# Token-choice experts: the second expert's gates are widened once the first's have landed, and the rests of the weight stacks are made one unit later

## The chip, the cores and the metric

The kernel runs on all eight cores of one Trainium2 chip. Every core works on 4 of the 32 batch entries, by itself, with copies of all weights; no data goes between the cores. The time is in device microseconds of the slowest core. The engines are TensorE (PE, with its weight loads as PEld), VectorE (DVE), ScalarE (ACT), GpSimd (POOL) and SyncE (SP), which issues the DMAs.

## The reference

The model is a macaron of two layers over x of 32 x 256 tokens of width 128. The part that matters here is the second layer's expert block, which is computed twice:

```python
def _L1_ffn_ref(x, shared_up, shared_down, routed_up, routed_down, router_w):
    shared_out = _expert(x, shared_up[0], shared_down[0])
    probs = jax.nn.softmax(jnp.einsum('bsh,he->bse', x, router_w), axis=-1)
    top_k_prob, top_k_idx = jax.lax.top_k(probs, 2)
    onehot = jax.nn.one_hot(top_k_idx, 8, dtype=x.dtype)
    gates = jnp.einsum('bsk,bske->bse', top_k_prob, onehot)
    for e in range(8):
        routed_out = routed_out + gates[..., e:e + 1] * _expert(x, routed_up[e], routed_down[e])
    return shared_out + routed_out + x
...
x = x + 0.5 * _L0_ffn_ref(_layernorm(x), ...)
x = x + _L0_attn_ref(_layernorm(x), ...)
x = x + 0.5 * _L0_ffn_ref(_layernorm(x), ...)
x = x + 0.5 * _L1_ffn_ref(_layernorm(x), ...)
x = x + _L1_attn_ref(_layernorm(x), ...)
x = x + 0.5 * _L1_ffn_ref(_layernorm(x), ...)
```

An expert is `gelu(x @ up) @ down` with 128 x 512 and 512 x 128 weights. All eight experts are computed for all tokens; a token's gate is its probability for its two best experts and zero for the others.

## The kernel before

The six lines of the model are six stages: a (expert choice), b (attention), c (expert choice), d (token choice), ec and em (attention with its MLP), f (token choice). Stages d and f are the function `token_choice`, with `first_time` true in d.

**Units.** A core's 1024 tokens are two halves of 512 columns. The nine experts (expert 0 is the shared one, then the eight routed ones) times two halves give 18 units m = 0 to 17; expert e = m // 2, half i = m % 2. The names below are those of the code:
- up(m), on TensorE: 12 matmuls into `ps_h`, in two halves of six. Numbers are split into a rounded part and a rest, so each product is three matmuls (lines 259 to 261): rounded by rounded, by the rest of the weights (`wl`, in the trace `k_stack_lo`), and the rest of the tokens by rounded weights.
- gelu(m), on ScalarE (line 432): `ps_h` to `h`, in two halves.
- The gating of unit m, `apply_gate`, on VectorE (line 487), for m of 2 and more: `h` times the expert's gate, which lies widened to all 128 partitions in `wide` (the trace calls its two buffers `d_gates_wide` and `d_xT`).
- The rounding of h, `round_h`, on ScalarE (line 442), makes hh(m); `rest_of_h` on VectorE (lines 494 and 496) makes hl(m).
- down(m), on TensorE: 12 matmuls into `ps_y`, which wait for hl(m).

**The order on the engines** is written out by hand as loops over m. TensorE runs up(m), then down(m-1). ScalarE runs the rounding of unit m-1, gelu(m), and at even m the rounding of the next stack. VectorE runs hl(m-1), then the gating of unit m. Engines wait for each other through counting semaphores, each engine in its own order.

**Weight stacks.** Expert k's weights, up and down, are stack k. Only stage d makes them; stage f uses them again. SyncE loads the raw stack (`load_stack`, lines 265 to 270) into one of two buffers, so load k waits for the rest of stack k-2 (semaphore `s_wl`). ScalarE rounds stack k at the end of unit 2k-2 (`round_weights`, line 425). VectorE makes its rest (`rest_of_weights`, line 477, stacks 2 to 8), in the same unit 2k-2, behind that unit's gating. In up(2k) TensorE waits for it, by this line in `up`:

```python
                if first_time and i == 0:
                    pe.wait_ge(S["s_wl"], e + 1)
```

**The gates.** They are known after unit 1. TensorE turns them, ScalarE stores them to `gT`, SyncE writes them to memory (`gate_rows`, line 326) and reads each expert's row back to all 128 partitions (`widen_gates`, line 321), 256 KB for each half. There are two buffers, so the row of routed expert r waits for the gating of expert r-2 (line 319). SyncE's loop, r = 0 to 7, puts the stack loads and the loads for stage ec between.

Of the kernel before, what the change touches and what calls it, by code (L numbers as in the profile page):

```python
# [27 lines left out]
UNITS = TILES // UT  # L28
# [130 lines left out]
def layernorm_stats(dve, T, st, tmp, s_stats, s_var, ts=slice(0, TILES), earlier=0):  # L159

    x, mean = T["x"], T["mean"]
    for t in range(TILES)[ts]:
        ins = dve.bn_stats(st[:, t, :], x[:, t, :])
    ins.then_inc(s_stats, 1)
    dve.wait_ge(s_stats, earlier + 1)
    chain = Chain(dve, s_var, 3 * earlier)

    dve.tensor_tensor(mean[:, ts], st[:, ts, 1], st[:, ts, 4], ALU.add)
    dve.tensor_tensor(tmp[:, 0, ts], st[:, ts, 1], st[:, ts, 4], ALU.subtract)
    chain(dve.tensor_tensor(tmp[:, 1, ts], st[:, ts, 2], st[:, ts, 5], ALU.add))  # L170
    dve.tensor_scalar(mean[:, ts], mean[:, ts], 0.5, None, ALU.mult)
    dve.scalar_tensor_tensor(tmp[:, 0, ts], tmp[:, 0, ts], 0.25, tmp[:, 0, ts], ALU.mult, ALU.mult)
    chain(dve.tensor_scalar(tmp[:, 1, ts], tmp[:, 1, ts], 1.0 / D, EPS, ALU.mult, ALU.add))
    chain(dve.tensor_tensor(tmp[:, 1, ts], tmp[:, 1, ts], tmp[:, 0, ts], ALU.add))
# [20 lines left out]
def top2_gates(dve, chain, act_sems, nc, T, n, gate, s_gates):  # L195

    lg, prio = T["logits"], T["prio"]
    red = n.sb("red", [P, 2, TILES])
    left, key, hot = (n.sb(k, [P, TILES, E]) for k in ("left", "key", "hot"))
    softmax_experts(chain, (*act_sems, dve), nc, T, red)  # L200
    for place in range(2):
        among = left if place else lg
        chain(dve.tensor_reduce(red[:, 0, :], among[:, :, :], AX.X, ALU.max))
        chain(dve.tensor_tensor(key[:, :, :], among[:, :, :], bcast(red[:, 0, :], E), ALU.is_equal))

        chain(dve.tensor_tensor(key[:, :, :], key[:, :, :], prio[:, :].unsqueeze(1).to_broadcast([P, TILES, E]), ALU.mult))
        chain(dve.tensor_reduce(red[:, 1, :], key[:, :, :], AX.X, ALU.max))
        chain(dve.tensor_tensor(hot[:, :, :], key[:, :, :], bcast(red[:, 1, :], E), ALU.is_equal))

        chain(dve.scalar_tensor_tensor(left[:, :, :], hot[:, :, :], -2.0, among[:, :, :], ALU.mult, ALU.add))  # L210
    chain(dve.tensor_scalar(key[:, :, :], left[:, :, :], 0.0, 0.5, ALU.is_lt, ALU.mult))
    dve.tensor_tensor(gate, key[:, :, :], lg[:, :, :], ALU.mult).then_inc(s_gates, 1)
# [51 lines left out]
def load_stack(sp, S, k):  # L264

    if k >= 2:
        sp.wait_ge(S["s_wl"], k - 1)
    raw, done = S["raw"][k % 2], S["s_raw"][k % 2]
    sp.dma_start(raw[:, 0, :], S["weights"][k][0]).then_inc(done, 16)
    sp.dma_start(raw[:, 1, :].rearrange("p (c d) -> p c d", c=FC), S["weights"][k][1]).then_inc(done, 16)  # L270


def token_choice(nc, tag, T, router, S, gate_rows, first_time, pool_late=None, loads=(), store=None, known=0):
# [4 lines left out]
    NE = E + 1  # L278
# [3 lines left out]
    with ExitStack() as ctx:  # L282
# [20 lines left out]
        s_turn, s_gT, s_wide = n.sem("gates_turned"), n.sem("gates_stored"), [[n.sem(f"gates_wide{b}{i}") for i in range(UNITS)] for b in range(2)]  # L303
# [6 lines left out]
        def tiles(u):  # L310
            return slice(u * UT, (u + 1) * UT)

        @block.sync
        def _(sp):
            def widen_gates(r):

                if r >= 2:
                    sp.wait_ge(s_gated[0], UNITS * (r - 1))
                    sp.wait_ge(s_gated[1], UNITS * (r - 1))
                for i in range(UNITS):  # L320
                    sp.dma_start(wide[r % 2][:, i, :], gate_rows[r:r + 1, i * UW:(i + 1) * UW].to_broadcast([P, UW])).then_inc(s_wide[r % 2][i], 16)

            if first_time:
                load_stack(sp, S, 2)
            sp.wait_ge(s_gT, UNITS)
            sp.dma_start(gate_rows[:, :], gT[:, :, :].rearrange("e u w -> e (u w)")).then_inc(s_rows, 16)
            sp.wait_ge(s_rows, 16)
            for r in range(E):
                if first_time and 2 <= r and r + 2 < NE:
                    load_stack(sp, S, r + 2)  # L330
                widen_gates(r)
                if first_time and r == 1:
                    load_stack(sp, S, 3)

                for dst, src, done in loads[4 * (r - 2):4 * (r - 1)] if r >= 2 else ():
                    sp.dma_start(dst, src).then_inc(done, 16)
            if store is not None:

                for i in range(UNITS):
                    sp.wait_ge(s_added, i + 1)  # L340
                    sp.dma_start(store[0][:, tiles(i), :], x[:, tiles(i), :]).then_inc(store[1], 16)
                sp.wait_ge(store[1], 16 * UNITS)
# [130 lines left out]
        @block.vector  # L473
        def _(dve):
            def rest_of_weights(k, parts):
                dve.wait_ge(S["s_wh"], k + 1)
                ins = dve.tensor_tensor(wl[k][:, parts, :], S["raw"][k % 2][:, parts, :], wh[k][:, parts, :].bitcast(F32), ALU.subtract)
                if parts.stop == 2:
                    ins.then_inc(S["s_wl"], 1)

            def apply_gate(m):
                r, i = divmod(m - SHARED, UNITS)
                dve.wait_ge(s_wide[r % 2][i], 16 * (r // 2 + 1))
                for half in range(2):
                    dve.wait_ge(s_gelu[half], m + 1)
                    part = h[m % 2][:, HALVES[half], :]
                    dve.tensor_tensor(part, part, wide[r % 2][:, i, :].unsqueeze(1).to_broadcast([P, FC // 2, UW]), ALU.mult).then_inc(s_gated[half], 1)  # L487

            def rest_of_h(m):
                for half in range(2):  # L490
                    dve.wait_ge(s_hi[half], m + 1)
                    dst, src, rounded = (t[m % 2][:, HALVES[half], :] for t in (hl, h, hh))
                    if m < SHARED:
                        dve.scalar_tensor_tensor(dst, src, 0.5, rounded.bitcast(F32), ALU.mult, ALU.subtract).then_inc(s_lo[half], 1)
                    else:
                        dve.tensor_tensor(dst, src, rounded.bitcast(F32), ALU.subtract).then_inc(s_lo[half], 1)  # L496

            for u in range(known, UNITS):
                layernorm_stats(dve, T, st, tmp, s_stats, s_var, tiles(u), u - known)
            for u in range(UNITS):  # L500
                if u >= known:
                    dve.wait_ge(s_rstd, u - known + 1)
                for t in range(u * UT, (u + 1) * UT):
                    ins = dve.tensor_scalar(xn[:, t, :], x[:, t, :], mean[:, t:t + 1], rstd[:, t:t + 1], ALU.subtract, ALU.mult)
                ins.then_inc(s_xn, 1)
            if first_time:
                rest_of_weights(1, slice(0, 1))
            for u in range(UNITS):
                dve.wait_ge(s_xh, u + 1)
                cols = slice(u * UW, (u + 1) * UW)  # L510
                dve.tensor_tensor(xl[:, cols], ps_g[:, u, :], xh[:, cols].bitcast(F32), ALU.subtract).then_inc(s_xl, 1)
            chain = Chain(dve, s_c)
            dve.wait_ge(s_lgc, UNITS)
            top2_gates(dve, chain, (s_in, s_out), nc, T, n, gates[:, :, :], s_gates)
            for m in range(NU + 1):
                if m >= 1:
                    rest_of_h(m - 1)
                if first_time and m == 1:
                    rest_of_weights(1, slice(1, 2))
                if SHARED <= m < NU:  # L520
                    apply_gate(m)
                if first_time and m % 2 == 0 and 2 <= m // 2 + 1 < NE:
                    rest_of_weights(m // 2 + 1, slice(0, 2))
                if m == SHARED + 1:
                    dve.wait_ge(s_xn, UNITS)
                    dve.scalar_tensor_tensor(x[:, :, :], xn[:, :, :], 0.5, x[:, :, :], ALU.mult, ALU.add)
            for i in range(UNITS):
                dve.wait_ge(s_back, i + 1)
                ts = slice(i * UT, (i + 1) * UT)
                dve.tensor_tensor(x[:, ts, :], ps_g[:, i, :].rearrange("p (t d) -> p t d", d=D), x[:, ts, :], ALU.add).then_inc(s_added, 1)  # L530
# [1391 lines left out]
```

## Time and profile before

| | |
|---|---|
| median of 3 runs | 634.36 us (633.9 to 634.38) |
| the profiled execution, its own time | 634.0 us |
| its span, first to last instruction, slowest core | 632.1 us (the cores: 626.0 to 632.1) |
| busy, slowest core | TensorE 555.3, VectorE 461.7, ScalarE 371.7, GpSimd 155.7 us |
| stage d, core 7 | 255 to 374 us of the span |
| stage f, core 7 | from about 514 us to the end |

A matmul's busy time overlaps that of the next: one of 128 x 512 is listed with about 0.39 us, and a new one starts every 0.23 us. So the pace of TensorE is read from starts, not from durations. A row of the timeline gives the start, the length, engine, line, operation, output and inputs, the number of merged instructions, and in brackets the engine's idle time ahead of it with what ended it. The trace is of core 7 unless a group says another core.

### The profile page before, as it was taken

How to read it: one execution, taken by the hardware profiler on the slowest of the kernel's cores; microseconds unless marked ns; L12 is line 12 of the kernel's file. 1: busy time of each engine (PE TensorE's matmuls, PEld its weight loads, DVE VectorE, ACT ScalarE, POOL GpSimd, SP SyncE). 2: the span in 40 equal slices, each digit the busy share in tenths (PEclk: the TensorE clock that was granted, in tenths of full speed). 3: DMA queues.
4: the chain of work that ended last, by engine and by line, in shares of the span. 5: the costliest groups of instructions: out<-in, count | busy, mean ns of one | idle time of the engine just before them, and what ended most of it. 6: DMA issues, size and time to landing. Idle time of an engine off the chain costs nothing. (4 is left out here: it accounts for less than half of the span.)

```text
span 632.1 us, 10024 instructions; the slowest of 8 cores (626.0 to 632.1 us)
## 1 busy us (share of the span) xinstructions
PE 555.3 (88%) x3544; PEld 459.1 (73%) x3544; DVE 461.7 (73%) x1122; ACT 371.7 (59%) x560; POOL 155.7 (25%) x146
## 2 busy tenths in 40 slices
PE   4399987999857998889999987999997959999996
PEld 3298866777636998667888856888876847888884
DVE  3859857777547386869999967676873476988885
ACT  2269525777622575577787834666654318777774
POOL 4686854010042344100000865101000120000000
PEclk9989969999976799798999999999999979999999
DMA  7421201111000000145633000100100001111111
GB/s 181 123 67 39 63 2 33 26 27 36 1 0 1 1 2 2 33 103 137 130 84 111 20 0 17 35 18 22 31 2 1 1 1 52 52 59 41 33 35 34
DMA packets 27943, 26.18 MB, mean 41 GB/s; under 512 B 4095, under 2 KB 21139, under 8 KB 27894
## 3 DMA queue, kind: packets, MB, share of 16 engines
q1 hardware_dynamic: 27894, 25.54, 15.1%
q8 instruction: 29, 0.48, 0.3%
q14 instruction: 20, 0.16, 0.1%
HBM read 21.27 MB, written 0.59 MB: 35 GB/s over the span
## 5 line engine op out<-in xcount | busy, mean ns | idle before, releaser
L668 DVE CUSTOM_DVE_ANT_0 ec_sums<-ec_ps_s,k_within 128x256 f32<-128x256 f32 x128 | 48.3, 421 | 20.9 <-PE ec_ps_s L849 20.4
L1035 ACT ACTIVATE ec_pT<-ec_ps_t 128x512 f32<-128x512 f32 x64 | 38.2, 599 | 31.3 <-PE ec_ps_t L871 30.3
L662 DVE TENSOR_REDUCE b_mx<-b_ps_s 128x2 f32<-128x512 f32 x64 | 43.2, 687 | 18.1 <-PE b_ps_s L849 18.0
L1035 ACT ACTIVATE b_pT<-b_ps_t 128x512 f32<-128x512 f32 x64 | 37.9, 598 | 20.7 <-PE b_ps_t L862 20.0
L432 ACT ACTIVATE f_h<-f_ps_h 128x1024 f32<-128x1024 f32 x36 | 36.8, 1028 | 17.9 <-PE f_ps_h L261 17.9
L432 ACT ACTIVATE d_h<-d_ps_h 128x1024 f32<-128x1024 f32 x36 | 36.6, 1027 | 15.4 <-PE d_ps_h L261 15.4
L442 ACT ACTIVATE d_hh<-d_h 128x1024 fp32r<-128x1024 f32 x36 | 37.2, 1057 | 7.1 <-DVE d_h L487 7.0
L442 ACT ACTIVATE f_hh<-f_h 128x1024 fp32r<-128x1024 f32 x36 | 38.0, 1062 | 5.0 <-DVE f_h L487 4.8
L862 PE MATMUL b_ps_t<-b_qm,b_kz 128*128 128x256 f32 x128 | 36.0, 317 | 3.5 <-DVE b_qm L676 2.2
L496 DVE TENSOR_TENSOR f_hl<-f_h,f_hh 128x1024 fp32r<-128x1024 f32 x32 | 38.8, 1222 | 0.1
L496 DVE TENSOR_TENSOR d_hl<-d_h,d_hh 128x1024 fp32r<-128x1024 f32 x32 | 37.9, 1221 | 0.3
L862 PE MATMUL ec_ps_t<-ec_qm,ec_kz 128*128 128x256 f32 x128 | 36.4, 315 | 1.3 <-DVE ec_qm L676 0.9
L849 PE MATMUL b_ps_s<-b_kz,b_qs 128*128 128x256 f32 x128 | 32.3, 286 | 3.0 <-DMA b_kz<-b_ks 2.0
L849 PE MATMUL ec_ps_s<-ec_kz,ec_qs 128*128 128x256 f32 x128 | 32.4, 286 | 2.6 <-DMA ec_kz<-ec_ks 1.5
L862 PEld LDWEIGHTS b_ps_t<-b_qm,b_kz 128*128 128x128 f32 x128 | 23.1, 188 | 13.0 <-ACT b_pT L1035 6.6
L259 PE MATMUL d_ps_y<-d_hh,k_stack_hi 128*128 128x512 f32 x72 | 29.1, 404 | 3.6 <-DVE d_hl L496 3.6
L1378 POOL TENSOR_SCALAR a_spread<-k_time,a_tg_sum 65x256 fp32r<-65x256 f32 x16 | 29.8, 1876 | 6.5 <-PE a_ps_o L1683 5.1
L862 PEld LDWEIGHTS ec_ps_t<-ec_qm,ec_kz 128*128 128x128 f32 x128 | 23.4, 189 | 8.8 <-ACT ec_pT L1035 5.6
L259 PE MATMUL d_ps_h<-d_xh,k_stack_hi 128*128 128x512 f32 x72 | 29.0, 402 | 0.6 <-ACT d_h L432 0.6
L259 PE MATMUL f_ps_h<-f_xh,k_stack_hi 128*128 128x512 f32 x72 | 28.7, 399 | 0.6 <-ACT f_h L432 0.6
L259 PE MATMUL f_ps_y<-f_hh,k_stack_hi 128*128 128x512 f32 x72 | 28.6, 397 | 0.7 <-DVE f_hl L496 0.7
L261 PE MATMUL d_ps_y<-d_hl,k_stack_hi 128*128 128x512 f32 x72 | 28.9, 401 | 0.0
(545 smaller groups left out, 1726.8 us busy)
## 6 DMA issues: line engine op xcount, KB each, us to landing
k_rawstack<-in_L_ffn_w SPq DMA_DIRECT2D x12, 256.0 KB, 3.5
k_rawstack<-in_L_ffn_routed_up SPq DMA_DIRECT2D x8, 256.0 KB, 2.8
k_rawstack<-in_L_ffn_routed_down SPq DMA_DIRECT2D x8, 256.0 KB, 3.2
d_gates_wide<-gate_rows SPq DMA_DIRECT2D x8, 256.0 KB, 5.2
d_xT<-gate_rows SPq DMA_DIRECT2D x8, 256.0 KB, 3.7
f_gates_wide<-gate_rows SPq DMA_DIRECT2D x8, 256.0 KB, 3.5
f_xT<-gate_rows SPq DMA_DIRECT2D x8, 256.0 KB, 3.4
b_kz<-b_ks SPq DMA_DIRECT2D x28, 64.0 KB, 2.0
```

Of the source, the lines that this page charges most:

```text
L259: pe.matmul(out, wa[cols], ma, start=first, stop=False)
L261: return pe.matmul(out, wa[cols], mb, start=False, stop=last)
L432: act.activation(h[m % 2][:, HALVES[half], :], ps_h[:, HALVES[half], :], ACT.Gelu).then_inc(s_gelu[half], 1)
L442: act.activation(hh[m % 2][:, HALVES[half], :], h[m % 2][:, HALVES[half], :], ACT.Copy, scale=0.5 if m < SHARED else 1.0).then_inc(s_hi[ha ...
L496: dve.tensor_tensor(dst, src, rounded.bitcast(F32), ALU.subtract).then_inc(s_lo[half], 1)
L662: ins = dve.tensor_reduce(mx[:, u, :], ps_s[:, head % 2, :, :], AX.X, ALU.max)
L668: ins = dve.tensor_tensor_reduce(sums[:, head % 2, c, :], ps_s[:, head % 2, c, :], dist["within"][:, c, :], 1.0, LOWEST, ALU.add, ALU.max, ...
L849: ins = pe.matmul(ps_s[:, head % 2, c, :], qs[n % 2][:, g, c * P:(c + 1) * P], kz[n % 3][:, g, h, :], start=True, stop=True)
L862: ins = pe.matmul(ps_t[:, head % 2, c, :], kz[n % 3][:, g, h, c * P:(c + 1) * P], qm[n % 2][:, g, :], start=c == 0 or dist is None, stop=d ...
L1035: act.activation(pT[:, head % (QUADS * HG), :, :], ps_t[:, head % 2, :, :], ACT.Exp, scale=SM_SCALE).then_inc(sem["probs"], 1)
L1378: ins = eng.tensor_scalar(spread[:, e % RING, b, :], T["time"][:, :], tg_sum[:, 0, k:k + 1], None, ALU.is_equal)
```

## The change

SyncE waits, in stages d and f, until both transfers of the first routed expert's gates have landed before it issues those of the second. And VectorE makes the rest of stack k in unit 2k-1 instead of unit 2k-2, so stack 2 in unit 3, stack 8 in unit 15. ScalarE's rounding of the stacks stays where it was. All of the diff:

```diff
@@ -328,6 +328,10 @@
             for r in range(E):
                 if first_time and 2 <= r and r + 2 < NE:
                     load_stack(sp, S, r + 2)
+                if r == 1:
+
+                    for i in range(UNITS):
+                        sp.wait_ge(s_wide[0][i], 16)
                 widen_gates(r)
                 if first_time and r == 1:
                     load_stack(sp, S, 3)
@@ -519,7 +523,7 @@
                     rest_of_weights(1, slice(1, 2))
                 if SHARED <= m < NU:
                     apply_gate(m)
-                if first_time and m % 2 == 0 and 2 <= m // 2 + 1 < NE:
+                if first_time and m % 2 == 1 and 2 <= m // 2 + 1 < NE:
                     rest_of_weights(m // 2 + 1, slice(0, 2))
                 if m == SHARED + 1:
                     dve.wait_ge(s_xn, UNITS)
```

VectorE in stage d, from hl(1) to the gating of unit 5, as the program before has it (`d_h0` and `d_h1` are h of even and odd units, `k_stack_lo2` is the rest of stack 2, x2 the two halves):

```order
L494 SCALAR_TENSOR_TENSOR d_hl1<-d_h1,d_hh1 128x1024 x2
L487 TENSOR_TENSOR d_h0<-d_h0,d_gates_wide 128x1024 x2
L477 TENSOR_TENSOR k_stack_lo2<-k_rawstack0,k_stack_hi2 128x1024
L496 TENSOR_TENSOR d_hl0<-d_h0,d_hh0 128x1024 x2
L487 TENSOR_TENSOR d_h1<-d_h1,d_gates_wide 128x1024 x2
L526 SCALAR_TENSOR_TENSOR k_x<-d_xn,k_x 128x1024
L496 TENSOR_TENSOR d_hl1<-d_h1,d_hh1 128x1024 x2
L487 TENSOR_TENSOR d_h0<-d_h0,d_xT 128x1024 x2
L477 TENSOR_TENSOR k_stack_lo3<-k_rawstack1,k_stack_hi3 128x1024
L496 TENSOR_TENSOR d_hl0<-d_h0,d_hh0 128x1024 x2
L487 TENSOR_TENSOR d_h1<-d_h1,d_xT 128x1024 x2
```

The same stretch of VectorE in the changed program, whose lines stand four further on:

```order
L498 SCALAR_TENSOR_TENSOR d_hl1<-d_h1,d_hh1 128x1024 x2
L491 TENSOR_TENSOR d_h0<-d_h0,d_gates_wide 128x1024 x2
L500 TENSOR_TENSOR d_hl0<-d_h0,d_hh0 128x1024 x2
L491 TENSOR_TENSOR d_h1<-d_h1,d_gates_wide 128x1024 x2
L481 TENSOR_TENSOR k_stack_lo2<-k_rawstack0,k_stack_hi2 128x1024
L530 SCALAR_TENSOR_TENSOR k_x<-d_xn,k_x 128x1024
L500 TENSOR_TENSOR d_hl1<-d_h1,d_hh1 128x1024 x2
L491 TENSOR_TENSOR d_h0<-d_h0,d_xT 128x1024 x2
L500 TENSOR_TENSOR d_hl0<-d_h0,d_hh0 128x1024 x2
L491 TENSOR_TENSOR d_h1<-d_h1,d_xT 128x1024 x2
L481 TENSOR_TENSOR k_stack_lo3<-k_rawstack1,k_stack_hi3 128x1024
```

The rest of a stack went from behind an even unit's gating to behind the next odd unit's, past one hl and one gating; TensorE's order is the same in both.

SyncE in stage d after the change, from the write of the gates on (a semaphore is printed with the name that it had in an earlier stage: `a_rows_turned` and `a_probs` are here the landings of the first expert's two transfers):

```order
L326 DMA gate_rows<-d_gT 8x1024 [waits a_exp_done]
L321 DMA d_gates_wide<-gate_rows 128x512 [waits a_rounds]
L321 DMA d_gates_wide<-gate_rows 128x512
L321 DMA d_xT<-gate_rows 128x512 [waits a_rows_turned,a_probs]
L321 DMA d_xT<-gate_rows 128x512
L269 DMA k_rawstack<-in_L_ffn_routed_up 128x512 [waits k_stack_lo]
L270 DMA k_rawstack<-in_L_ffn_routed_down 128x4x128
```

Nothing is reordered here; the second expert's two transfers and the load of stack 3 stand behind a wait that was not there before.

## Rows read from the trace of the kernel before

**Rows 1.** The page, busy time of each engine.
```profile
PE 555.3 (88%) x3544; PEld 459.1 (73%) x3544; DVE 461.7 (73%) x1122; ACT 371.7 (59%) x560; POOL 155.7 (25%) x146
```

**Rows 2.** The cores: the two slowest.
```profile
core 0: 632.1 us, clock 0.953
...
core 7: 632.1 us, clock 0.954
```

**Rows 3.** Waits, 253 to 380 us (waiting line, releaser, us in total, times, longest).
```profile
DVE d_h L487 <- DMA d_gates_wide<-gate_rows: 4.6, 1, 4.6
```

**Rows 4.** Timeline, core 7, hl(2), down(2) and the head of up(4).
```profile
283.92 2.36 DVE L496 TENSOR_TENSOR d_hl<-d_h,d_hh 128x1024 fp32r<-128x1024 f32 x2
...
285.20 0.50 PE L259 MATMUL d_ps_y<-d_hh,k_stack_hi 128*128 128x512 f32 x1 [2.88 <-DVE d_hl L496]
...
286.69 0.60 PE L259 MATMUL d_ps_y<-d_hh,k_stack_hi 128*128 128x512 f32 x1
...
289.22 0.63 PE L259 MATMUL d_ps_h<-d_xh,k_stack_hi 128*128 128x512 f32 x1
...
290.08 0.43 PE L261 MATMUL d_ps_h<-d_xl,k_stack_hi 128*128 128x512 f32 x1
```

**Rows 5.** Windows, core 7: busy us of each engine, granted clock, DMA share, GB/s.
```profile
288.00:290.00 2.00, 2.00 (x6) 1.60 (x5) 2.00 (x3) 1.62 (x2) 0.00 (x0) 0.50 0.06 13
```

**Rows 6.** Timeline, core 0, from the issue of the first gates to down(3).
```profile
274.05 0.81 SPq L321 DMA_DIRECT2D d_gates_wide<-gate_rows  x2
...
279.64 2.36 DVE L487 TENSOR_TENSOR d_h<-d_h,d_gates_wide 128x1024 f32<-128x1024 f32 x2 [4.14 <-DMA d_gates_wide<-gate_rows]
281.91 1.22 DVE L477 TENSOR_TENSOR k_stack_lo<-k_rawstack,k_stack_hi 128x1024 fp32r<-128x1024 f32 x1
...
284.32 0.50 PE L259 MATMUL d_ps_y<-d_hh,k_stack_hi 128*128 128x512 f32 x1 [2.44 <-DVE d_hl L496]
...
287.23 0.39 PE L259 MATMUL d_ps_h<-d_xh,k_stack_hi 128*128 128x512 f32 x1
...
290.00 0.19 PEld L259 LDWEIGHTS d_ps_y<-d_hh,k_stack_hi 128*128 128x128 f32 x1 [0.24 <-DVE d_hl L496]
```

**Rows 7.** Windows, core 0, while its first gates are under way (columns as above).
```profile
275.00:279.00 4.00, 4.00 (x19) 3.21 (x18) 0.49 (x1) 2.90 (x3) 0.00 (x0) 1.00 0.77 159
```

**Rows 8.** DMA issues (KB each, us to landing): core 1, 272.2; core 7, 300.7.
```profile
d_gates_wide<-gate_rows SPq DMA_DIRECT2D x1, 256.0 KB, 3.1
...
d_xT<-gate_rows SPq DMA_DIRECT2D x1, 256.0 KB, 3.7
```

**Rows 9.** Timeline, core 7, units 8 and 9: rest of stack 5, up(9), up(10).
```profile
317.28 1.22 DVE L477 TENSOR_TENSOR k_stack_lo<-k_rawstack,k_stack_hi 128x1024 fp32r<-128x1024 f32 x1
...
317.68 0.39 PE L259 MATMUL d_ps_h<-d_xh,k_stack_hi 128*128 128x512 f32 x1
...
320.69 1.03 ACT L432 ACTIVATE d_h<-d_ps_h 128x1024 f32<-128x1024 f32 x1 [0.38 <-PE d_ps_h L261]
320.69 2.35 DVE L487 TENSOR_TENSOR d_h<-d_h,d_xT 128x1024 f32<-128x1024 f32 x2
...
323.29 0.39 PE L259 MATMUL d_ps_h<-d_xh,k_stack_hi 128*128 128x512 f32 x1
```

**Rows 10.** Core 7: load 8 and the widening behind it, its landing, unit 14's gating.
```profile
329.75 9.25 SPq L269 DMA_DIRECT2D k_rawstack<-in_L_ffn_routed_up  x1
...
339.58 1.55 SPq L321 DMA_DIRECT2D d_gates_wide<-gate_rows  x1
...
d_gates_wide<-gate_rows SPq DMA_DIRECT2D x1, 256.0 KB, 7.6
...
348.45 2.56 DVE L487 TENSOR_TENSOR d_h<-d_h,d_gates_wide 128x1024 f32<-128x1024 f32 x2 [0.56 <-ACT d_h L432]
```

**Rows 11.** Timeline, core 7, stage f: first gating of unit 2, down(2).
```profile
536.63 2.36 DVE L487 TENSOR_TENSOR f_h<-f_h,f_gates_wide 128x1024 f32<-128x1024 f32 x2 [1.78 <-DMA f_gates_wide<-gate_rows]
...
541.08 0.39 PE L259 MATMUL f_ps_y<-f_hh,k_stack_hi 128*128 128x512 f32 x1
```

## The prediction

> **What bounds the kernel now.** I read the busy table first, then the two slowest cores, then stage d (the first token-choice stage, 255 to 374 us) on the timeline, because both edits act there. TensorE is busy 88% of the span, VectorE 73% [rows 1], so time is lost where TensorE waits. The time is that of the slowest core, and cores 0 and 7 tie at 632.1 us [rows 2]; both must be followed. The profiled execution took 634.0 us, 1.9 more than its span, and stands 0.36 under the median of the runs, 634.36.
>
> In stage d a unit m is 12 matmuls up and 12 down. TensorE runs up(m), then down(m-1). The distance from one up to the next is (323.29 - 317.68) = 5.61 us [rows 9], so a block of 12 is 2.8 us. This is the pace while nothing is late. Two things are to be seen against it.
>
> First, unit 2, the first gated one. On core 7 VectorE waits 4.6 us for the first expert's widened gates [rows 3], the chain behind it makes TensorE idle 2.88 us before down(2), and then eight matmuls from 286.69 to 290.08 run at a spacing of 0.42 us [rows 4]: the granted clock there is 0.50, the lower level of 1.2 GHz, after that idle time [rows 5]. At full spacing (5.61 / 24 = 0.234) they would take 1.87 us, so 1.5 us is lost. On core 0 the first transfer is issued at 274.05, VectorE starts at 279.64, TensorE idles 2.44 us before down(2), and no clock is lost; up(4) begins at 287.23, and two waits like the 0.24 us at 290.00 stand before down(3) and down(4) [rows 6].
>
> Second, the rest of a stack. Up(2k) needs the rest of stack k. Before the change VectorE makes it in unit 2k-2 (at 317.28 for stack 5, long before up(10) at 323.29), so it is never waited for [rows 9].
>
> **The change part by part.**
>
> *1. The held-back widening, stage d.* SyncE issues the first expert's two transfers, waits until both have landed, and only then issues the next two and the load of stack 3. No computing engine has a new wait from this. Those two transfers are needed at unit 4, two units (11 us) later, and that load at the rounding of stack 3, in the same unit; a delay of 4 us is covered by that (past 11 us each further one would be a wait of VectorE). What the first transfers gain must be bounded. On core 0 the first of 256 KB takes 279.64 - 274.05 = 5.6 us. It cannot gain less than nothing, since only later work is taken away. The quickest row is core 1 with 3.1 us. A pair alone on its queue later in stage d takes 3.7 us on core 7 [rows 8]. I take 3.7, because it is a pair without followers among eight busy cores; ends 3.1 and 5.6.
> Why it should shorten at all: from 275 to 279 core 0's DMA engines moved 4 us x 159 GB/s = 636 KB, and the first 256 KB were still not complete at the end of it [rows 7]; more than two transfers were being served at once. Against this stands a rule of the Trainium skill (DMA: Bandwidth & Descriptors, section Queues, rings and completion order): on each DMA engine a queue's descriptors are consumed in ring order, though a later one may finish first. By it alone the followers don't hold the first transfer back and its 5.6 us stay, which gives 639.8; the 636 KB above speak against taking it so strictly. The result of that case is worked out as a rival from rows.
>
> *2. The first rest, out of unit 2.* The rest of stack 2 (1.22 us, at 281.91 on core 0 [rows 6]) stood between the gating of unit 2 and the making of hl(2) that down(2) waits for. It leaves. Gates 1.9 us sooner and about 1.1 us from this are 3.0, more than the idle 2.44 and 2.88 us: both waits before down(2) go (if they did not, they would be late by what is missing of 3.0). But the rest now comes after the gating of unit 3, and up(4) waits for it. From VectorE's start on the gates the chain is gating(2) 2.36, hl(2) 2.35, gating(3) 2.35, rest 1.22 (durations as in [rows 6, 9]), some 8.3 us. On core 0 it starts at 274.05 + 3.7 = 277.75, so up(4) begins at 286.05 instead of 287.23: 1.2 us gained. The two waits of 0.24 us go too, since TensorE is now later against VectorE: 0.5. On core 7 hl(2) begins 3.0 us sooner than 283.92, at 280.9; hl(2), gating(3), the rest and 0.06 put up(4) at 286.9 instead of 289.22, 2.3 gained; the rest of its slow matmuls gives another 0.5.
>
> *3. The other six rests, stacks 3 to 8.* Now the rest of stack k follows the gating of unit 2k-1, and up(2k) follows it. Gating needs the gelu of the unit's second half, which needs the end of the unit's up; TensorE has only down(2k-2), 2.8 us, to cover that. For unit 9 core 7 shows it: ScalarE's second gelu starts at 320.69 and takes 1.03, the gating pair from 320.69 takes 2.35 and ends at 323.04 [rows 9]. The rest behind it starts as closely as the old ones do (281.91, behind a pair that ends at 282.00 [rows 6]), at 322.95, and ends at 324.17; with the 0.06 us that TensorE took after the first half of hl(2) (283.92 + 1.22, then 285.20 [rows 4]), up(10) begins at 324.23 instead of 323.29: 0.94 us. Nothing is gained back between, as the next odd unit's gelu again hangs on its up. The lower end is an even unit, which ends its rest at 318.50 against an up at 317.68: 0.82. The upper end is a full rest, 1.22, unhidden. I take 0.94, the odd unit being the one that now carries it: 6 x 0.94 = 5.6 us, with ends 4.9 and 7.3.
>
> *4. SyncE's queue.* Stack loads wait for rests, so loads 4 to 8 are issued a unit later, right ahead of a widening instead of 4 us before it. A stack is used three units after its buffer comes free, so the loads themselves stay covered. One place is tight: a load issue that sits 9.25 us in the queue, a widening behind it at 339.58 that takes 7.6 us (347.2), and unit 14's gating at 348.45 [rows 10]: 1.25 us of cover. In the changed order what blocks the queue is issued 2.0 us later against unit 9 (a rest and two load issues) and has 512 KB more just ahead of it (3.3 us at the 159 GB/s of [rows 7], an estimate), while unit 14 moves 3 x 0.94 = 2.8 us. The cover becomes 2.0 to -1.3 us; I price it at nothing, since most of that span is cover, with 1.3 at the end of the range. GpSimd's preparation of stage ec waits for the last of these loads; it comes later by about what stage d's end does, and is priced at nothing too.
>
> *5. Stage f.* It has no stack loads, so only the held-back widening. VectorE waits 1.78 us there and starts at 536.63, but gating and the first half of hl(2) behind it (2.36 + 1.22) are ready at 540.2, before down(2) at 541.08 [rows 11]: TensorE waits for nothing, and nothing is gained.
>
> *Sum.* Core 0: 5.6 - 1.2 - 0.5 = +3.9. Core 7: 5.6 - 2.3 - 0.5 = +2.8. Core 0 decides: 634.0 + 3.9 = 637.9 against the profiled execution, 638.3 if it is added to the median; I forecast **638.1 us**, slower by 0.6%.
>
> **The rivals.**
> *The first transfers don't land sooner* (queue order, or other cores' traffic is what slows them). Then core 0 starts at 279.64, up(4) comes at 287.94, 0.7 later than now: 5.6 + 0.7 - 0.5 = +5.8, 639.8 us. For it: core 1's 3.1 us was with four followers too. Against it: the 636 KB.
> *The rests fit after all* (the other side). If the gating of the odd units ended early enough for the rest to end within down(2k-2), that is 0.94 us sooner than it does, up(2k) would not wait. Then only the gains are left: on core 0 2.44 + 0.5 = 2.9, giving 631.1 us. It decides where ScalarE's second gelu ends before 320.8 instead of 321.72; nothing in the change moves that.
> *The clock falls at up(4).* TensorE idles there about 1.5 to 2 us on the late cores. Core 7's clock fell after 2.88 us, core 0's did not after 2.44. If it falls, 1.5 us more, 639.6 us.
> *The change does little*: if the waits came to under half of the 0.94 us (2.8 in all), core 0 would end 1.1 later, 635.2 us, within what can be told.
>
> **How the numbers follow.** Forecast 0.64, no earlier landing 0.14, lower clock or the tight widening 0.08, little change 0.06, rests hidden 0.08. The forecast's own bounds are 3.1 us landing with 0.82 stalls (0.6 + 0.7 less, 636.8) and stalls of 1.22 (1.7 more, 639.8). The range is 635.2 to 641.1: from the case of little change to late landing with the widening's 1.3 on top. About 0.2% (1.3 us) is what a measurement here can tell from no change. Slower by more: the first three cases, 0.86; within it 0.06; faster 0.08.
>
> **What would show it.** After the change: TensorE waits at the head of up(4), up(6) ... up(16) for the rest of a stack, seven times, six of them near 0.9 us; no wait before down(2) on cores 0 and 7; VectorE starts on the first gates about 3.7 us after their issue; stage f's TensorE unchanged; unit 14 gated without a wait for DMA. It is wrong if TensorE doesn't wait at those heads, or if waits as large as before stand before down(2).

## The result and the profile after

The changed kernel takes **1.0081 times** the time of the kernel before, 95% interval 1.0056 to 1.0106. Its undisturbed runs took 637.18, 638.45 and 640.28 us beside 632.88 to 634.38 for the kernel before; three more of its six runs (649.6 to 686.8 us) were disturbed and are left out of the ratio, though not out of the median of 644.94. Run once more later (e11 below) it gave 1.0071 (1.0042 to 1.0101). The forecast was 638.1 us, the mean of the first three is 638.6. The profiled execution is the one of 640.28 us. The cores after, where the slowest is now core 2, and its page's busy table (against [rows 1, 2]):

```profile
core 0: 635.5 us, clock 0.956
...
core 2: 638.4 us, clock 0.952
...
core 7: 633.0 us, clock 0.959
```
```profile
PE 557.4 (87%) x3544; PEld 459.3 (72%) x3544; DVE 463.6 (73%) x1122; ACT 371.2 (58%) x560; POOL 152.2 (24%) x146
```

The numbers of instructions are those of before, and the busy times differ by 3.5 us at most; TensorE waits more. Waits of core 2 after, 253 to 380 us (waiting line, releaser, us in total, times, longest):

```profile
PE d_ps_h L259 <- DVE k_stack_lo L481: 5.7, 7, 1.5
...
DVE d_h L491 <- DMA d_gates_wide<-gate_rows: 3.7, 1, 3.7
...
PE d_ps_y L259 <- DVE d_hl L500: 2.7, 2, 1.7
```

The first line did not exist before: seven waits of TensorE for the rest of a stack. Timeline of core 2 after, from the issue of the first gates to up(4), then the heads of up(6) and up(8) (against [rows 4, 6]):

```profile
274.31 0.81 SPq L321 DMA_DIRECT2D d_gates_wide<-gate_rows  x2
...
279.52 2.36 DVE L491 TENSOR_TENSOR d_h<-d_h,d_gates_wide 128x1024 f32<-128x1024 f32 x2 [3.69 <-DMA d_gates_wide<-gate_rows]
280.19 0.79 SPq L321 DMA_DIRECT2D d_xT<-gate_rows  x2
...
283.21 0.50 PE L259 MATMUL d_ps_y<-d_hh,k_stack_hi 128*128 128x512 f32 x1 [1.00 <-DVE d_hl L500]
284.21 2.35 DVE L491 TENSOR_TENSOR d_h<-d_h,d_gates_wide 128x1024 f32<-128x1024 f32 x2
286.48 1.22 DVE L481 TENSOR_TENSOR k_stack_lo<-k_rawstack,k_stack_hi 128x1024 fp32r<-128x1024 f32 x1
...
287.75 0.50 PE L259 MATMUL d_ps_h<-d_xh,k_stack_hi 128*128 128x512 f32 x1 [1.47 <-DVE k_stack_lo L481]
...
299.93 0.50 PE L259 MATMUL d_ps_h<-d_xh,k_stack_hi 128*128 128x512 f32 x1 [0.70 <-DVE k_stack_lo L481]
...
312.11 0.50 PE L259 MATMUL d_ps_h<-d_xh,k_stack_hi 128*128 128x512 f32 x1 [0.70 <-DVE k_stack_lo L481]
```

From up(6) to up(8) it is 312.11 - 299.93 = 12.18 us, before 2 x 5.61 = 11.22: 0.96 lost for one stack. The bracket says only 0.70, because the end of the matmul ahead is modelled; the loss is read from starts. And on this core the first gates still took 279.52 - 274.31 = 5.2 us, with nothing behind them in its queue.

To see where the time is, stage d is cut at four starts on the timeline: up(2), up(4), up(16) and the last matmul of down(17). Us, by core:

| core, before / after | up(2) to up(4) | up(4) to up(16) | up(16) to the end of down(17) |
|---|---|---|---|
| 0 | 13.93 / 12.31 | 67.41 / 73.13 | 17.36 / 15.83 |
| 2 | 13.22 / 14.12 | 67.42 / 73.12 | 14.76 / 15.82 |
| 7 | 15.48 / 13.49 | 67.71 / 73.12 | 14.76 / 14.84 |
| median of eight | 13.16 / 12.77 | 67.43 / 73.12 | 14.76 / 15.83 |

The middle column, 5.7 us on every core, is the six steady rests. The first column is the gain, small and not on each core. The last column is a loss that the prediction had priced at nothing. It begins in these rows (timeline of core 2 after: VectorE's gating of unit 17, GpSimd's copy beside it):

```profile
369.17 1.04 POOL L1124 CAST k_aug<-k_rawaug 83x1024 fp32r<-83x1024 f32 x1
369.29 3.34 DVE L491 TENSOR_TENSOR d_h<-d_h,d_xT 128x1024 f32<-128x1024 f32 x2 [0.67 <-ACT d_h L436]
```

Before, on the same core, that gating took 2.56 us and the copy came after it (timeline of core 2 before):

```profile
364.01 2.56 DVE L487 TENSOR_TENSOR d_h<-d_h,d_xT 128x1024 f32<-128x1024 f32 x2 [0.68 <-ACT d_h L432]
```
```profile
364.09 4.02 POOL L1119 TENSOR_SCALAR k_within<-k_rawtab,k_neg 128x128 f32<-128x128 f32 x2
368.18 1.66 POOL L1120 CAST k_aug<-k_rawaug 83x1024 fp32r<-83x1024 f32 x1
```

The same meeting of copy and gating stood on one core before the change, core 0, and there it was followed by a lower clock (timeline of core 0 before, then its window, columns as in [rows 5]):

```profile
362.94 1.04 POOL L1120 CAST k_aug<-k_rawaug 83x1024 fp32r<-83x1024 f32 x1
```
```profile
362.98 3.41 DVE L487 TENSOR_TENSOR d_h<-d_h,d_xT 128x1024 f32<-128x1024 f32 x2 [0.60 <-ACT d_h L432]
```
```profile
368.00:372.00 4.00, 4.00 (x12) 3.10 (x12) 0.86 (x1) 0.00 (x0) 0.00 (x0) 0.57 0.00 0
```

TensorE idled 1.76 us there, and the granted clock from 368 to 372 us was 0.57, near the lower level of 1.2 GHz; after the change core 0 has the same long gating and 1.69 us of idle time, and the clock stays at 1.00. That is its 17.36 against 15.83.

Core 2 also lost time outside stage d: 638.4 - 376.69, the start of its last matmul in stage d, is 261.7 us, on core 0 after it is 260.4, so 1.3 us less. Two stretches of core 2, 390 to 400 and 520 to 530 us, were granted a clock of 0.83 and 0.72 (core 0 after: 1.00 and 0.90), which goes with it.

### The profile page after: what moved, and what is told of

Same layout as the page of the kernel before. It is cut to its first block and busy times, and to the rows that moved or that the text cites. A ratio compares the mean times of both kernels' runs of the same rounds, so it can differ in the third digit from the quotient of the medians.

```text
span 638.4 us, 10026 instructions; the slowest of 8 cores (632.2 to 638.4 us)
## 1 busy us (share of the span) xinstructions
PE 557.4 (87%) x3544; PEld 459.3 (72%) x3544; DVE 463.6 (73%) x1122; ACT 371.2 (58%) x560; POOL 152.2 (24%) x146
## 5 line engine op out<-in xcount | busy, mean ns | idle before, releaser
L1382 POOL TENSOR_SCALAR a_spread<-k_time,a_tg_sum 65x256 fp32r<-65x256 f32 x16 | 28.1, 1771 | 9.1 <-PE a_ps_o L1687 7.8
L261 PE MATMUL d_ps_h<-d_xl,k_stack_hi 128*128 128x512 f32 x72 | 28.6, 397 | 0.0
```

Of the source, the lines that this page charges most:

```text
L261: return pe.matmul(out, wa[cols], mb, start=False, stop=last)
L1382: ins = eng.tensor_scalar(spread[:, e % RING, b, :], T["time"][:, :], tg_sum[:, 0, k:k + 1], None, ALU.is_equal)
```

## The experiments

Each is an edit of the kernel before or of the changed kernel, as its lines show. The table gives the same stretches (median of the eight cores, with the largest in brackets for the first of them), the time from the issue of the first gates to VectorE's start on them (mean of the cores, largest in brackets), and the ratio to the kernel before, timed beside it. Each row of stretches is one execution. Single cores stand apart from their medians: in the last stretch core 0 before (17.36), core 2 of e1 (15.82) and core 2 of e8 (16.97), in the middle one core 1 of e6 (72.02).

| kernel | first gates | up(2) to up(4) | up(4) to up(16) | to down(17) | ratio, 95% |
|---|---|---|---|---|---|
| before | 4.48 (5.6) | 13.16 (15.48) | 67.43 | 14.76 | 1 |
| after | 3.90 (5.2) | 12.77 (14.12) | 73.12 | 15.83 | 1.0081 (1.0056-1.0106) |
| e1 hold alone | 3.52 (4.0) | 11.78 (12.32) | 67.43 | 14.76 | 0.9969 (0.9955-0.9983) |
| e2 rests alone | 4.78 (6.9) | 13.92 (16.28) | 73.13 | 15.16 | 1.0097 (1.0084-1.0110) |
| e3 rest ahead of gating | 3.79 (4.6) | 11.29 (11.84) | 68.29 | 15.34 | 0.9966 (0.9953-0.9979) |
| e4 longer hold | 3.66 (4.5) | 11.59 (12.82) | 67.42 | 14.76 | 0.9963 (0.9946-0.9979) |
| e5 first rest alone | 3.78 (5.2) | 12.49 (14.25) | 67.38 | 14.76 | 0.9984 (0.9969-0.9999) |
| e6 three rests | 3.66 (4.4) | 12.61 (13.11) | 70.28 | 14.77 | 1.0022 (0.9998-1.0047) |
| e7 e3 with longer hold | 3.42 (4.1) | 11.22 (11.41) | 67.97 | 15.60 | 0.9990 (0.9966-1.0014) |
| e8 longest hold | 3.75 (5.0) | 11.58 (13.36) | 71.87 | 14.76 | no ratio |
| e9 first rest ahead, x later | 4.00 (4.9) | 11.51 (12.25) | 67.43 | 14.76 | 0.9951 (0.9928-0.9974) |
| e10 copies later | 3.57 (4.8) | 12.83 (13.70) | 73.12 | 15.43 | 1.0080 (1.0052-1.0107) |
| e11 the change again | 3.49 (4.6) | 12.19 (13.63) | 73.11 | 15.48 | 1.0071 (1.0042-1.0101) |

**The two edits apart.** e1 is the change without the moved rests, e2 the change without the hold:

```diff
 # e1, against the changed kernel
-                if first_time and m % 2 == 1 and 2 <= m // 2 + 1 < NE:
+                if first_time and m % 2 == 0 and 2 <= m // 2 + 1 < NE:
 # e2, against the changed kernel
-                if r == 1:
-
-                    for i in range(UNITS):
-                        sp.wait_ge(s_wide[0][i], 16)
```

> Only the held-back widening; the rests stay in the even units. Theory (the loss is made by the six or seven waits for rests, the hold-back alone is worth little because the first landing came only 0.6 us sooner on average, 3.9 against 4.5 us from issue to VectorE's start): no wait of TensorE for k_stack_lo, first landings as in the changed kernel (mean about 3.9 us, not 3.1 on all cores), time 0 to 2 us below the kernel before, 632 to 634. Rival A (the hold-back itself costs, by a late second widening or load 3): slower than before by 1 us or more, with a wait at unit 4 for d_xT or for the rounding of stack 3. Rival B (the hold-back is worth its full 1.9 us and more on the slowest core): 631 or less.

> Only the moved rests; the second widening is issued as before. Theory (each of the six steady rests behind an odd unit's gating costs TensorE 0.97 us, and the first one is a wait at up(4) that takes the place of part of the wait before down(2)): seven waits of TensorE for k_stack_lo, up to up over two units 12.2 us instead of 11.2, time 5 to 6.5 us above the kernel before, 638.6 to 640. Landings of the first gates as before, mean 4.5 us. Rival (the loss of the changed kernel comes for the most part from the hold-back or from SyncE's queue): less than 3 us above the kernel before.

Both times came out by the theory: the hold alone is 0.3% faster, 2.0 us, the rests alone are 1.0% slower, 6.0 us. The first gates of e1 landed sooner than expected, in 3.52 us on average instead of 3.9. The wait for the rests is in e2 and not in e1. Waits of core 3 of e2, 253 to 380 us, then of core 2 of e1:

```profile
PE d_ps_h L259 <- DVE k_stack_lo L477: 5.7, 7, 1.5
DVE d_h L487 <- DMA d_gates_wide<-gate_rows: 4.0, 1, 4.0
```
```profile
PE d_ps_y L259 <- DVE d_hl L500: 2.6, 2, 1.8
DVE d_h L491 <- DMA d_gates_wide<-gate_rows: 2.5, 1, 2.5
```

e1's core 2 has one wait of 1.8 in down(17), where k_aug met the gating (3.42 us) as on core 0 before, and 0.83 before down(2), none for a rest.

**Why the rest is late.** e3 keeps the rest in unit 2k-1 but puts it ahead of that unit's gating:

```diff
+                if first_time and m % 2 == 1 and 2 <= m // 2 + 1 < NE:
+                    rest_of_weights(m // 2 + 1, slice(0, 2))
                 if SHARED <= m < NU:
                     apply_gate(m)
-                if first_time and m % 2 == 1 and 2 <= m // 2 + 1 < NE:
-                    rest_of_weights(m // 2 + 1, slice(0, 2))
```

> Both edits, but the rest of stack k stands in unit 2k-1 ahead of that unit's gating, behind the hl of the unit before. Theory (the rest is late only because it hangs behind the odd unit's gating, which hangs on ScalarE's second gelu and so on up(2k-1)): it is done some 2.4 us before up(2k) comes, so no wait for k_stack_lo at up(6) to up(16), up to up over two units 11.2 us; the first gated unit keeps its gain, down(2) comes sooner than before; time 0 to 3 us below the kernel before, 631 to 634. Rival A (VectorE in the odd unit is simply too full for the rest, 2.35 + 1.22 + 2.35 = 5.92 us against a unit of 5.61, and cannot catch up in the even one): waits of TensorE of 0.3 us or more for d_hl in each odd unit or for the rest, 2 us or more above the kernel before. Rival B (the loss is from SyncE's later loads, not from VectorE's order): the time stays near that of the changed kernel, 638 to 640.

All seven waits for a rest are gone, with the same units and the same loads as in the change. So it is the place behind the gating, which hangs on ScalarE's second gelu and with it on TensorE's own up, and neither the odd unit nor SyncE's later loads. Rival A has a small part: VectorE is full around unit 3, and down(3) waits up to 0.94 us there (waits of core 6 of e3, the worst, 253 to 380 us):

```profile
DVE d_h L491 <- DMA d_gates_wide<-gate_rows: 5.2, 2, 3.0
...
PE d_ps_y L259 <- DVE d_hl L500: 2.3, 4, 0.9
```

**How the loss adds up.** e5 moves only the rest of stack 2, e6 those of stacks 3, 5 and 7 (both with the hold):

```diff
 # e5, against the changed kernel
+                if first_time and m % 2 == (m // 2 + 1 == 2) and 2 <= m // 2 + 1 < NE:
 # e6, against the changed kernel
+                if first_time and m % 2 == (m // 2 + 1 in (3, 5, 7)) and 2 <= m // 2 + 1 < NE:
```

> Hold-back, and of the seven moved rests only the first (stack 2, in unit 3); the other six stay in even units. Against the hold-back alone (ratio 0.9969, 2.0 us below the kernel before). Theory: with the first landing at L, up(4) came at L + 7.5 us at the earliest with the rest in unit 2 (gating 2.36, rest 1.1, half of hl(2) 1.22, down(2) 2.8), and comes at L + 8.3 with it in unit 3 (gating, hl(2), gating(3), rest), so this move by itself costs 0.7 to 1 us on a core with a late landing and more on an early one: one wait for k_stack_lo at up(4) of 0.7 to 1.5 us, none at up(6) to up(16), time 0.5 to 1.5 us below the kernel before. Rival (the first move is a gain, since down(2) no longer waits): 2.5 us or more below the kernel before.

> Hold-back, and the rests of stacks 3, 5 and 7 in odd units, those of 2, 4, 6 and 8 in even ones: half the dose of the steady waits. Theory (each of them is 0.97 us of TensorE, not given back in the units between): three waits for k_stack_lo, at up(6), up(10) and up(14), 2.9 us above the hold-back alone, so 0.5 to 1.5 us above the kernel before. Rival (an even rest in between lets TensorE and VectorE catch up, and only a row of odd ones costs): within 1 us of the hold-back alone, so 1 us or more below the kernel before.

In e6 up(4) to up(16) is 70.28, that is 2.86 more than 67.42, 0.95 for each of three rests; the full change has 5.7 for six. Nothing is given back in the units between. Core 1 alone had 72.02: VectorE waited 3.27 us for the gates of unit 14 there, and TensorE 1.49 us before down(14). Waits of core 0 of e6, 253 to 380 us:

```profile
PE d_ps_h L259 <- DVE k_stack_lo L481: 2.1, 3, 0.7
```

By the times e5 lies 1.0 us above e1 (0.15% of 634 us), but the two intervals overlap. The traces tell it where the gates landed alike: up(2) to up(4) is 12.11 on core 7 of e5 (landing 3.10) against 11.39 on core 4 of e1 (3.12), and 13.42 on core 5 of e5 (4.42) against 12.69 on core 4 of e4 (4.41). So the first of the seven moves is a loss too, of 0.7 us with an early landing and with a late one; 0.7 to 1 had been expected with a late one and more with an early one. The gain in the change's first column is the hold's alone.

**What slows the first gates.** e4 lets SyncE wait until unit 2 is gated, e8 until unit 3 is (a 2 in place of the last 1 below); the rests stand as before the change:

```diff
 # e4, SyncE, against the changed kernel
                 if r == 1:
-
-                    for i in range(UNITS):
-                        sp.wait_ge(s_wide[0][i], 16)
+                    sp.wait_ge(s_gated[1], 1)
```

> Rests in even units; SyncE holds the second widening and load 3 until unit 2 is gated (in stages d and f), so they cannot fall into any other core's first landing unless that core is some 5 us apart. Theory (after the changed kernel's hold-back the first landing is still stretched to 5.2 us on some cores by the traffic of the other cores, which send their second pair and load 3 at that time): landings of the first gates fall to 3.1 to 3.7 us on nearly all cores, mean 3.4 or less; time 631 to 633.5. Rival A (the first transfers of the eight cores slow each other, reading and writing at the same time, or something else is in the way): landings stay at a mean of 3.9 or more with cores at 4.5 to 5.2. Rival B (the later second widening or load 3 is now waited for): a new wait of VectorE at unit 4 or of ScalarE at the rounding of stack 3, and a time above before.

> For the landings alone: rests in even units, the second widening and load 3 held until both gatings of units 2 and 3 are done in their first... that is, until the second half of unit 3 is gated, some 5.7 us later than in the run that waits for unit 2. Theory (what still made 4.4 us on three cores there was other cores' second widening and load 3): with these some 10 us behind the first landing, all eight cores land in 3.1 to 3.6 us. Rival (the eight cores' first transfers slow each other, or other traffic does): two or more cores still take 4.2 us or more. The price of the delay is a wait of VectorE at unit 4 of up to 3 us, so the time may lie 0 to 3 us above that run; it is not what this run is for.

e4's time is as expected, 0.37% under the kernel before, without a new wait at unit 4. But the theory of the landings fell. In e4 five cores have 3.1 to 3.4 us, but cores 4, 5 and 6 have 4.4, and in e8, with all followers some 8 us behind the landing, cores 0, 1 and 5 still take 4.8, 5.0 and 4.3. On such a core hardly anything else of its own is under way (one instruction load of 0.01 MB). Timeline and window of core 5 of e4, from the issue to VectorE's start (window columns as in [rows 5]):

```profile
273.88 0.81 SPq L321 DMA_DIRECT2D d_gates_wide<-gate_rows  x2
278.34 2.36 DVE L490 TENSOR_TENSOR d_h<-d_h,d_gates_wide 128x1024 f32<-128x1024 f32 x2 [3.03 <-DMA d_gates_wide<-gate_rows]
...
280.73 0.79 SPq L321 DMA_DIRECT2D d_xT<-gate_rows  x2
```
```profile
273.90:278.30 4.40, 4.40 (x21) 3.52 (x20) 1.41 (x2) 3.00 (x3) 0.00 (x0) 1.00 0.49 106
```

That is 4.4 x 106 = 466 KB in 4.4 us, while core 3 of the same run moved 3.0 x 165 = 495 KB in 3.0 us (the window of core 3):

```profile
273.90:276.90 3.00, 3.00 (x15) 2.40 (x14) 1.39 (x2) 1.82 (x2) 0.00 (x0) 1.00 0.48 165
```

The same two transfers run at two speeds, so the cause lies outside the core's own queue; whether it is the other cores' first gates or other traffic of theirs these runs don't tell, as one core's trace can't be laid in time against another's. e8 also shows how far the hold may go: the load of stack 3 comes too late for ScalarE, and up(4) to up(16) is 4.4 us longer than in e4, more than the 3 expected. Waits of its core 1, 253 to 380 us:

```profile
PE d_ps_y L259 <- DVE d_hl L499: 7.5, 3, 4.9
ACT k_stack_hi L428 <- DMA k_rawstack<-in_L_ffn_routed_down: 6.0, 1, 6.0
...
DVE d_h L490 <- DMA d_xT<-gate_rows: 3.7, 1, 3.7
```

**Together, and the best version.** e7 is e3 with e4's wait. e9 has e4's wait, the rest of stack 2 in unit 3 ahead of the gating, the other six in even units, and x later:

```diff
 # e9, VectorE, against the kernel before
+                if first_time and m == 3:
+                    rest_of_weights(2, slice(0, 2))
                 if SHARED <= m < NU:
                     apply_gate(m)
-                if first_time and m % 2 == 0 and 2 <= m // 2 + 1 < NE:
+                if first_time and m % 2 == 0 and 3 <= m // 2 + 1 < NE:
                     rest_of_weights(m // 2 + 1, slice(0, 2))
-                if m == SHARED + 1:
+                if m == (9 if first_time else SHARED + 1):
```

> The rests in odd units ahead of the gating (as in the run with both edits so ordered) and the second widening and load 3 held until unit 2 is gated. Theory (the two gains are for the most part the same 2 us, that of the first gated unit, and add little): no wait for k_stack_lo, 2 to 3.5 us below the kernel before, 630.5 to 632.3. Rival (they add): 630 or less.

> The second widening and load 3 held until unit 2 is gated; the rest of stack 2 in unit 3 ahead of that unit's gating; the other six rests in even units as before the change; in the first token-choice stage VectorE's addition of half of xn to x, 1.2 us, moved from unit 3 to unit 9, where nothing waits for it. Theory (the best places, term by term): up(2) to up(4) 11.22 us on nearly all cores (before 11.7 to 15.5), up(4) to up(16) 67.42 to 67.7 (before 67.42), up(16) to the last matmul of down(17) 14.76; 93.4 to 93.9 us in sum against 93.6 to 95.0 for the hold alone, so 2 to 3.5 us below the kernel before, on par with the long hold or up to 1 us better. Rival (VectorE is too full in units 3 and 4, as in the run with all rests ahead of the gating): waits for d_hl of 0.3 us or more in down(3) or down(4), and no better than the long hold.

e7 missed: its first column is the best of all, but its gain is not distinguishable from none. Its last stretch, 15.60 on five cores, doesn't explain that, as e3 has the same on four, and the three medians add up to 94.8 us in e7 and 94.9 in e3. The intervals of the two ratios overlap; why e7's times lie higher is not shown. e9 is the fastest, 0.49% under the kernel before and without a wait for a rest, though four of its cores had first gates of 4.5 to 4.9 us. It lies within the error of e1 and e4; that it is better than they are is not shown.

**GpSimd's copies.** e10 is the change with one wait of GpSimd ahead of its copy k_aug, and so of the two copies behind it; e11 is the change unedited:

```diff
 # e10, against the changed kernel: `hold` waits until unit 17 is gated
-                pool_late(pool)
+                pool_late(pool, lambda: pool.wait_ge(s_gated[1], NU - SHARED))
...
 # in distance_rows, which pool_late calls
+    hold()
     chain(pool.tensor_copy(S["aug"][:, :, :], raw["aug"][:, :, :]))
```

> The changed kernel, with GpSimd's last three copies for stage ec (k_aug, k_rows, k_tab) held until unit 17 is gated; nothing else differs. Theory (in the changed kernel they fall beside VectorE's gating of unit 17 on six of eight cores and stretch it from 2.56 to 3.3 us, which makes the stretch from up(16) to the last matmul of down(17) 15.83 instead of 14.76 us): gating of unit 17 back to about 2.6 us, that stretch back to 14.8 on all cores; time about 1 us below the changed kernel run beside it, if stage ec does not wait for the copies. Rival A (the long gating has another cause): the stretch stays at 15.8. Rival B (the copies now delay stage ec by as much): stretch 14.8 but no shorter time.

> The changed kernel once more, unedited, to stand beside the run with the later copies: 637 to 640 us, ratio to the kernel before 1.006 to 1.010; up(4) to up(16) 73.1 us; first landings again with one or two cores above 4.5 us, mean 3.5 to 3.9.

Timeline of core 2 of e10, VectorE's gating and hl of unit 17 and GpSimd's copy:

```profile
370.35 2.56 DVE L491 TENSOR_TENSOR d_h<-d_h,d_xT 128x1024 f32<-128x1024 f32 x2 [0.59 <-ACT d_h L436]
372.82 3.20 DVE L500 TENSOR_TENSOR d_hl<-d_h,d_hh 128x1024 fp32r<-128x1024 f32 x2
...
373.05 1.90 POOL L1125 CAST k_aug<-k_rawaug 83x1024 fp32r<-83x1024 f32 x1 [2.81 <-DVE d_h L491]
```

The gating is back at 2.56 us, so the copy was what stretched it; but now it stretches hl(17), 3.20 against 2.55, and the stretch falls to 15.43, not to 14.8. The cause is shown, the remedy failed: 1.0080 beside 1.0071 for the unedited change. How many cores have the copy start just ahead of the gating differs from execution to execution: six in the change's, four in e11's, three in e2's, one in those of the kernel before and of e1.

## Why the prediction came out as it did, step by step

- **Step 3, the six steady rests: right.** 0.95 us each (5.7 in sum) against 0.94 (5.6), and not because VectorE is short of time: e3 makes the same rests in the same units without the waits.
- **Step 1, the first landing: the mean right, its use wrong.** I put 3.7 us, from a row that is no pair alone (core 7 before issued four loads of 64 KB from 0.85 us behind it on), so that the mean came out as put is partly luck; the eleven profiled kernels with a hold average 3.7, the two without 4.6. But I gave every core this value. The time is that of the slowest core, and in each run one core or more had 4.0 to 5.2. The late landing that stood as a rival is what core 2 had: its up(2) to up(4) became 0.90 longer, the rival said 0.7 for core 0. The Trainium skill (DMA: Bandwidth & Descriptors, section Queues, rings and completion order) says that descriptors are consumed in ring order on each DMA engine; taken as strictly as the rival took it, that would have left the landing unchanged. The averages, 4.6 without and 3.7 with the hold, speak against taking it so (all eight cores hold back at once, so whose followers it was is not told apart). The 4.4 us without any follower on the queue show that followers are not all of it.
- **Step 2, the first rest: the gain at up(4) about right on these two cores, but it is the hold's.** Up(4) came 1.62 us (core 0) and 1.99 us (core 7) sooner after up(2), against 1.2 and 2.3 predicted. Moving the rest out of unit 2 by itself costs 0.7 us where the gates land alike (e5). The further 0.5 us hardly existed. On core 0 the two waits of 0.24 are idle time of the weight loads; the matmuls there start 0.30 and 0.29 us apart instead of 0.23, so they were worth 0.13 together. Core 7's slow matmuls were worth 0.3 (67.71 against 67.42). No wait is left before down(2) on core 0; 0.38 us is left on core 7, where none was expected.
- **Step 4, SyncE's queue: the price of nothing held for TensorE, GpSimd's did not.** VectorE did wait for unit 14's gates on core 7, 1.48 us, and on core 6, 0.96, at most a little past the lower bound of 1.3, and up(4) to up(16) is 73.12 there as elsewhere, so TensorE lost nothing in the change (in e6 one core lost 1.5 us to such a wait). But "it comes later by about what stage d's end does" was the step that failed: GpSimd's first instruction on core 2 went from 7.56 us ahead of up(16) to 9.37 ahead (348.11 and 355.67, then 351.50 and 360.87), 1.8 us sooner against it, and the copy k_aug from 12.51 behind up(16) to 8.30 behind, where the gating of unit 17 is; between the two, GpSimd's own instructions took 17.67 us instead of 20.07. The earlier start is not the whole reason: over the eight cores it moved by 0.5 us on average, from 8.2 to 8.7 us ahead of up(16), and core 6 had the long gating with a later one (7.86 before, 7.27 after). What shifts the copy stays open. On six of eight cores the last stretch is 15.8 to 15.9 us, 1.07 more than the 14.76 that seven cores had before. Core 0, on which the forecast was built, had the meeting and the lower clock there before the change (17.36 us) and got 1.53 back, as the clock no longer fell.
- **Step 5, stage f: right.** TensorE waits for hl once there, 0.7 us in down(17), in both profiles, and not before down(2).
- **The rivals.** Lower clock at up(4): not seen, core 2 waited 1.47 us there, the granted clock from 286 to 300 us is 1.00, and its up(4) to up(16) is 73.12 as on the other cores. Rests hidden: no. That the time came out within 0.1% of the forecast is partly luck. Core 0, which was to decide it, lost -1.62 + 5.72 - 1.53 = 2.6 us in stage d instead of 3.9. Core 2 decided it, 0.90 + 5.70 + 1.06 = 7.7 us longer than its own stage d before, 4.4 us longer than core 0's before (103.06 against 98.70), and it lost 1.3 us more outside it than core 0 after.

Unit 14's wait in the profile of core 7 after, which no table above shows:

```profile
349.12 2.36 DVE L491 TENSOR_TENSOR d_h<-d_h,d_gates_wide 128x1024 f32<-128x1024 f32 x2 [1.48 <-DMA d_gates_wide<-gate_rows]
```

## What to carry to other kernels

When an operation moves along an in-order engine, ask what the instruction now ahead of it hangs on: the rest of 1.2 us cost little by its length (e3, in the same odd units, lost 0.9 us in all from up(4) to up(16)), and 0.95 us each time by standing behind a gating that hangs on the very engine that waits for it. An edit with two parts should be timed in parts: the hold was worth 2 us and the move cost 6, and together they hid that the first is worth keeping. Where the time is the slowest of eight cores, a transfer that lands in 3.1 to 5.2 us is to be priced by its late end.

## What the hardware showed that was not expected

- Which of the two starts first decided what VectorE lost to GpSimd's copy k_aug (83x1024). A half of a gating, 128x1024 with both inputs in SBUF, takes 1.22 us. Started while the copy was running, it took 2.00 us with 0.92 us of the copy left (core 2 after), 2.08 with 1.00 left (core 0 before), and 1.31 with 0.23 left (core 3 after). Where a half of hl had started 0.23 us ahead of the copy, it kept its 1.22 us, and the copy took 1.90 instead of 1.04 (core 2 of e10). The Trainium skill (SBUF — State Buffer, section Who interferes with whom) says that a VectorE instruction with two SBUF inputs contends with a GpSimd instruction that reads SBUF, and that the order of issue decides which of the two blocks. These numbers agree with it.
- Of two broadcast reads of 256 KB with no other transfer behind them on the core's queue, the first landed after 3.1 us on one core and after 4.4 (e4) or 5.2 (the change) on another of the same execution.
